# A vision-transformer tower in two stages: image 0's pixels loaded ahead of all weights, and the second stage begun inside the end of the first, with the expert gate computed in two turns

## What was changed

1. The DMA queue issues image 0's pixels first, then the token weights and the qkv weights, then image 1's pixels, and only then the 24 pieces of the projection weights. Before, image 0 came behind the token and qkv weights and image 1 behind the projection weights.
2. The gate is computed in two turns. The first is for images 0 to 60 (`EARLY`), inside the end of the first stage, the second for all 64 (only 61 to 63 are taken from it) during steps 2 to 5 of the second stage. So its softmax's Exp stands between Gelus on ScalarE.
3. The loads of the second stage's first images no longer wait for the last saves. They wait for all but the last saves, and `first_product` and Gelu of image 0 stand ahead of the last image's `turn_y2` and `high_y2`. The second stage's buffers begin at `after_weights`, over the first stage's pixel buffers, and image 0's second product takes other PSUM banks.
4. The expert weights are split earlier in the lists, and some small steps of the unrolled end change places with their neighbours on each engine.

```diff
-        used[0] = after_shared
+        used[0] = after_weights
         w1_sel = [take(128, 2, NKC, FF, dt=F16) for _ in range(2)]
...
+        assert used[0] <= after_pixels
...
+        y_bank = ((bank[3], X), (Y, W))
+        EARLY = B - 3
+        GATE_STEPS = 10
...
@@ SyncE: the start
+            first = Image(sp, 0, 0)
+            load_x(first, 0)
             sp.dma_start(tok_gam, tokGamma).then_inc(tok_in, 16)
             sp.dma_start(tok_raw, tokW).then_inc(tok_in, 16)
             sp.dma_start(tok_bet, tokBeta).then_inc(tok_in, 16)
 
             def step(im):
                 load_x(im, 6)
-                if im.stands_at(-LEAD_IN):
-                    load_weights()
-                if im.stands_at(1 - LEAD_IN):
+                if im.stands_at(-5):
                     load_later_weights()
...
-            for n in range(-LEAD_IN, 4):
+            load_weights()
+            for n in range(-5, 4):
                 step(Image(sp, n, n % 4))
...
@@ SyncE: the end of stage one
+            def load_first():
+                for s in range(2):
+                    sp.wait_ge(h1_saved[s], 16 * (B // 2 - 6))
+                    sp.wait_ge(y2_saved[s], 48 * (B // 2 - 6))
+                sp.wait_ge(patch_ready[1], B)
+                sp.wait_ge(square_sums_ready, B)
+                zero = Image(sp, 0, 0)
+                for d in range(2):
+                    load_normed(zero, d)
+                    load_h1(zero, d)
+                load_normed(zero, 2)
...
             save_h1(last, -5)
+            load_first()
+            save_y2(last, -5)
+            load_expert(1)
             save_h1(last, -4)
-            save_y2(last, -5)
             save_y2(last, -4)
             save_h1(last, -3)
-            load_expert(1)
+            save_y2(last, -3)
+            load_expert(2)
             save_h1(last, -2)
...
@@ ScalarE
+            def gate_exps(turn):
+                act.wait_ge(gate_step, GATE_STEPS * turn + 3)
+                n = (EARLY, B)[turn]
+                act.activation(g_exp[0:n], g_sub[0:n], ACT.Exp).then_inc(gate_exp, 1)
...
+            gate_exps(0)
             exps(last, 0, 11)
+            expert_high(2)
+            high_a(last, 0)
             norm_h1(last, -1)
-            high_a(last, 0)
             high_y2(last, -1)
-            expert_high(2)
             norm_h1(last, 0)
+            hidden_part(zero, 0, 0)
+            hidden_part(zero, 0, 1)
+            hidden_part(zero, 0, 2)
             high_y2(last, 0)
-            act.wait_ge(gate_step, 3)
-            act.activation(g_exp, g_sub, ACT.Exp).then_inc(gate_exp, 1)
...
             def step_2(im, more):
                 if more or im.index + 1 < B:
                     hidden(im, 1)
+                if im.stands_at(2):
+                    gate_exps(1)
...
@@ VectorE
+            gate_shift(0)
             residual(last, -1)
+            gate_choice(0)
+            turn_o(last, 0, 0)
             stats_h1(last, -1)
-            turn_o(last, 0, 0)
-            expert_low(1, 1)
             turn_o(last, 0, 1)
+            gate_weight(0)
             turn_o(last, 0, 2)
             norm_attn(last, 0)
+            gate_known(0)
             low_a(last, 0)
+            expert_low(2, 0)
             turn_a(last, 0)
             low_y2(last, -1)
+            expert_low(2, 1)
             residual(last, 0)
             stats_h1(last, 0)
-            expert_low(2, 0)
-            expert_low(2, 1)
+            experts_done()
+            choose(zero, 0)
+            choose(zero, 1)
+            low_hidden_part(zero, 0, 0)
+            low_hidden_part(zero, 0, 1)
+            low_hidden_part(zero, 0, 2)
             low_y2(last, 0)
...
                 if more:
                     choose_w2(im, 2, ahead)
+                if im.stands_at(2):
+                    gate_shift(1)
+                    gate_choice(1)
+                if im.stands_at(3):
+                    gate_weight(1)
+                if im.stands_at(5):
+                    gate_known(1)
...
@@ TensorE
             project_mm(last, 0)
+            first_product(zero, 0, 0)
+            first_product(zero, 0, 1)
+            first_product(zero, 0, 2)
             turn_y2(last, 0)
-            pe.wait_ge(y2T_high, B)
-            pe.wait_ge(h1_ready, B)
-            for k in range(NKC):
-                if k == 0:
-                    pe.wait_ge(later_weights_in, LATER_WEIGHTS * 16)
-                last = pe.matmul(X[0:B, 0:E], gate_sum[k * TAIL:128, k], gate_w[k * TAIL:128, k], start=(k == 0), stop=(k == NKC - 1))
-            last.then_inc(logits_ready, 1)
...
             def step_2(im, more):
                 for m in range(3):
                     if more or im.index + 1 < B:
                         first_product(im, 1, m)
                     second_product(im, m)
+                if im.stands_at(2):
+                    gate_logits(1)
+                if im.stands_at(4):
+                    gate_spread(1)
```

More of the change, by code:

```diff
@@ L343, in over_images_2 @@
         def over_images_2(engine, step):
[L345 to L348, removed]
+            for n in range(6):
+                step(Image(engine, n, n % 4), True)
+            with engine.Fori(0, TURNS_2 - 1) as turn:
+                for n in range(6, 10):
                     step(Image(engine, engine.snap(turn * 4 + n), n % 4), True)
@@ L1040, in _ @@
             exps(last, -3, 6)
+            square_x(last, 0)
             exps(last, -3, 7)
@@ L1094, in _ @@
             exps(last, -1, 10)
+            high_qk(last, 0, 1)
+            high_qk(last, 0, 0)
+            expert_high(1)
             exps(last, -1, 11)
@@ L1631, in _ @@
[L1631 to L1646, removed]
@@ new lines, in _ @@
+            residual(last, -6)
+            low_qk(last, -4, 0)
+            tokens(last, -3)
+            turn_o(last, -5, 0)
+            queries(last, -4, 0)
+            stats_h1(last, -6)
+            queries(last, -4, 1)
+            low_y(last, -3)
+            stats_tokens(last, -3)
+            sum_qk(last, -3, 0)
+            turn_o(last, -5, 1)
+            sum_qk(last, -3, 1)
+            root_qk(last, -3, 0)
+            root_qk(last, -3, 1)
+            turn_o(last, -5, 2)
+            root_qk(last, -3, 2)
@@ new lines, in _ @@
+            norm_attn(last, -5)
+            root_qk(last, -3, 3)
+            root_qk(last, -3, 4)
+            root_qk(last, -3, 5)
+            root_qk(last, -3, 6)
+            root_qk(last, -3, 7)
+            low_a(last, -5)
+            root_qk(last, -3, 8)
+            turn_a(last, -5)
+            root_qk(last, -3, 9)
+            root_qk(last, -3, 10)
+            norm_qk(last, -3, 1)
+            norm_qk(last, -3, 0)
+            low_y2(last, -6)
+            low_qk(last, -3, 1)
+            token_stats(last, -2)
@@ new lines, in _ @@
+            low_qk(last, -3, 0)
+            residual(last, -5)
+            tokens(last, -2)
+            queries(last, -3, 0)
+            turn_o(last, -4, 0)
+            stats_h1(last, -5)
+            stats_tokens(last, -2)
+            turn_o(last, -4, 1)
+            low_y(last, -2)
+            queries(last, -3, 1)
+            expert_low(0, 0)
+            sum_qk(last, -2, 0)
+            turn_o(last, -4, 2)
+            sum_qk(last, -2, 1)
+            norm_attn(last, -4)
+            root_qk(last, -2, 0)
@@ new lines, in _ @@
+            root_qk(last, -2, 1)
+            root_qk(last, -2, 2)
+            root_qk(last, -2, 3)
+            root_qk(last, -2, 4)
+            root_qk(last, -2, 5)
+            root_qk(last, -2, 6)
+            root_qk(last, -2, 7)
+            low_a(last, -4)
+            root_qk(last, -2, 8)
+            root_qk(last, -2, 9)
+            root_qk(last, -2, 10)
+            turn_a(last, -4)
+            norm_qk(last, -2, 1)
+            norm_qk(last, -2, 0)
+            low_y2(last, -5)
+            token_stats(last, -1)
@@ new lines, in _ @@
+            low_qk(last, -2, 1)
+            low_qk(last, -2, 0)
+            tokens(last, -1)
+            residual(last, -4)
+            queries(last, -2, 0)
+            stats_tokens(last, -1)
+            turn_o(last, -3, 0)
+            stats_h1(last, -4)
+            low_y(last, -1)
+            turn_o(last, -3, 1)
+            queries(last, -2, 1)
+            expert_low(0, 1)
+            turn_o(last, -3, 2)
+            sum_qk(last, -1, 0)
+            norm_attn(last, -3)
+            sum_qk(last, -1, 1)
@@ new lines, in _ @@
+            root_qk(last, -1, 0)
+            root_qk(last, -1, 1)
+            root_qk(last, -1, 2)
+            low_a(last, -3)
+            root_qk(last, -1, 3)
+            root_qk(last, -1, 4)
+            root_qk(last, -1, 5)
+            root_qk(last, -1, 6)
+            root_qk(last, -1, 7)
+            turn_a(last, -3)
+            root_qk(last, -1, 8)
+            low_y2(last, -4)
+            root_qk(last, -1, 9)
+            root_qk(last, -1, 10)
+            token_stats(last, 0)
+            norm_qk(last, -1, 1)
@@ new lines, in _ @@
```

(166 more changed lines are left out.)

524 lines of the change are left out of this document (153 added, 371 removed).

## The program it belongs to

```python
# tokens: the image plus its four diagonal shifts by 8, in 16x16 patches, normalised, times W
x_cat = x + xp[:, :, :-s2, :-s2] + xp[:, :, :-s2, s2:] + xp[:, :, s2:, s2:] + xp[:, :, s2:, :-s2]
t = (t - mu) * rsqrt(var + EPS) * gamma + beta
h = einsum('bnp,dp->bnd', t, W) + b
# attention: 12 heads of 16, q and k normalised
h = h + attention(layernorm(h)) @ proj_weight.T
# feed-forward: for each image one expert of three, chosen by the gate
x = layernorm(h)
scores = softmax(mean(x, axis=1) @ Wg.T, axis=-1)
_, idx = top_k(scores, 1)
y = gelu(x @ W1[e] + b1[e], approximate=False) @ W2[e] + b2[e]     # e = idx of the image
h = h + y * scores[e]
```

## Where the time went without the edit

| | |
|---|---|
| time, median of 3 | 1404.12 us (1402.84 to 1406.41) |
| profiled execution | 1406.41 us, span 1404.6 us |
| PE busy | 1311.6 us (93%) |
| DVE busy | 1149.2 us (82%) |
| ACT busy | 1032.0 us (73%) |
| POOL busy | 853.8 us (61%) |
| DMA | 142.66 MB, 102 GB/s |

### Profiler output for the unedited kernel

How to read it: one execution, slowest core, us unless ns; L and a number is a source line. 1 busy time by engine, 2 the same in 40 slices (tenths; PEclk the granted TensorE clock), 3 DMA queues, 4 the chain that set the end, 5 groups by cost and what they waited for, 6 DMA issues and landing times.

```text
span 1404.6 us, 44796 instructions
## 1 busy us (share of the span) xinstructions
PE 1311.6 (93%) x14888; PEld 1109.6 (79%) x14888; DVE 1149.2 (82%) x3391; ACT 1032.0 (73%) x2383; POOL 853.8 (61%) x914
## 2 busy tenths in 40 slices
PE   4878999999999999999999999998749999999998
PEld 3666777777777777877777777777549999999998
DVE  3677888888888888888888888889757777777776
ACT  1557888888888888888888888897735555555554
POOL 5979989889889888899898898974110000000000
PEclk9889999999999999999999999999759999999999
DMA  4344433423333333233333333310232333233232
GB/s 155 112 141 131 129 102 99 135 95 106 127 99 116 113 99 132 97 101 133 97 111 121 99 127 101 101 59 26 66 89 81 84 85 91 81 88 89 82 89 74
DMA packets 76575, 142.66 MB, mean 102 GB/s; under 512 B 10887, under 2 KB 59241, under 8 KB 76491
## 3 DMA queue, kind: packets, MB, share of 16 engines
q1 hardware_dynamic: 76524, 142.02, 32.4%
HBM read 109.86 MB, written 32.11 MB: 101 GB/s over the span
## 4 chain that ended last, share of the span: by engine, by line
PE 78%; DVE 8%; issue 3%; ACT 2%; POOL 2%; DMA 0%; DVEq 0%; SPq 0%; POOLq 0%; ACTq 0%
PE bank L1901 22%; PE bank L1931 14%; PE bank L2301 14%; PE bank L2031 10%; PE bank L1993 5%; PE bank L2045 5%; PE bank L2011 4%; PE bank L1954 3%; ACT arena L783 1%; PE bank L2058 1%; DVE bank L1330 1%; PE bank L1942 1%; DVE arena L1407 1%; DVE bank L1298 1%; DVE arena L1414 1%
## 5 line engine op out<-in xcount | busy, mean ns | idle before, releaser
L1901 PE MATMUL bank<-arena 128*128 128x196 f16 (+3 forms) x3200 | 384.7, 268 | 7.0 <-DMA arena<-y_scratch 3.4
L802 ACT ACTIVATE arena<-bank 98x392 f32<-98x392 f32 x768 | 339.2, 499 | 57.7 <-PE bank L2011 57.7
L1901 PEld LDWEIGHTS bank<-arena 128*128 128x128 f16 (+2 forms) x3200 | 298.1, 110 | 67.2 <-issue 42.3
L1931 PE MATMUL bank<-arena 128*98 128x193 f32 x1536 | 281.4, 332 | 28.1 <-ACT arena L783 21.6
L1931 PEld LDWEIGHTS bank<-arena 128*98 128x98 f32 x1536 | 244.0, 166 | 40.6 <-issue 39.7
L2301 PE MATMUL bank<-arena 128*98 128x192 f16 x2304 | 221.0, 246 | 0.0
L2301 PEld LDWEIGHTS bank<-arena 128*98 128x98 f16 x2304 | 198.8, 124 | 0.0
L546 POOL TENSOR_TENSOR arena<-arena 128x1260 f32<-128x1260 f32 x64 | 184.4, 2881 | 14.2 <-DMA arena<-in_own 14.2
L2031 PE MATMUL bank<-arena 98*32 98x196 f32 x3072 | 171.9, 342 | 7.0 <-DVE arena L1382 4.7
L1135 ACT ACTIVATE arena<-arena 128x392 f16<-128x392 f32 x192 | 101.8, 530 | 103.9 <-PE bank L2301 103.8
L565 POOL TENSOR_TENSOR arena<-arena 128x1176 f32<-128x1176 f32 x64 | 173.4, 2709 | 0.1
(11 more groups left out here) (119 smaller groups left out, 2193.1 us busy)
## 6 DMA issues: line engine op xcount, KB each, us to landing
arena<-in_opposite SPq DMA_DIRECT2D x64, 675.0 KB, 4.1
arena<-in_own SPq DMA_DIRECT2D x64, 588.0 KB, 5.2
h_scratch<-arena SPq DMA_DIRECT2D x64, 147.0 KB
arena<-h_scratch SPq DMA_DIRECT2D x64, 147.0 KB
out<-arena SPq DMA_DIRECT2D x64, 147.0 KB
y_scratch<-arena SPq DMA_DIRECT2D x128, 49.0 KB, 1.9
y_scratch<-arena SPq DMA_DIRECT2D x64, 98.0 KB, 2.1
arena<-y_scratch SPq DMA_DIRECT2D x64, 98.0 KB, 2.4
```

Of the source, the lines that this page charges most:

```text
L802: last = act.activation(prob[h], S[h % 4][0:T, 0:2 * G], ACT.Exp, scale=HD ** 0.5 / (S_QK * S_QK))
L1901: last = pe.matmul(dst, left(x_half, w_half, chunk, slice(0, rows)), right(x_half, w_half, chunk, slice(0, rows)), start=(n == 0), stop=(n ...
L1931: last = pe.matmul(X[0:T, j * (D + 1):(j + 1) * (D + 1)], xcat[s][:, c, j * T:(j + 1) * T], tok_full[:, c], start=(c == 0), stop=(c == CB ...
```

## Forecast, written ahead of the run

TensorE, busy 50.00 of 50 us in the second stage, was taken as the bound, so an earlier start there comes through to the end. -9 - 4.5 + 1.5 = -12 gave 1392 us, between 1385 and 1399.

## Measured

New time over old: 0.9951, so close to no change.

| | before | after |
|---|---|---|
| time, median of 5 | 1404.12 us (1402.56 to 1406.41) | 1397.49 us (1396.59 to 1399.27) |
| profiled span | 1404.6 us | 1397.5 us |

The ratio is 0.9951 (95% interval 0.994 to 0.9961): the change took 6.9 us off by the ratio, between 5.5 and 8.4, and 6.6 by the two medians. The profiled executions of both kernels are the slowest of their five (1406.41 and 1399.27 us), so differences of one or two us between traces are within what one kernel does from run to run.

A forecast was written before the change was run, and what follows sets the result against it.

The forecast's parts named there:

- The passage: Between the two stages: image 0's first product starts near 1033.5 us instead of 1043.59, about 10 us earlier, net 9 us.
- the third expert's split: On VectorE at the passage: the third expert's low halves stand partly ahead of the projection's end, put at 2 us.
- The start: First loads: with pixels first GpSimd starts 3.5 us earlier, image 1's wait mostly goes; of some 6 us, 4.5 for TensorE.
- the late weights: At the start: token weights come later with pixels first; cancelling the start was part of the slower case, about 1410 us.
- The second turn of the gate: In the second stage: two ScalarE table switches and about twelve small VectorE operations, within engines with slack; costs 1.5 us.

## Review

### Why the prediction was right, and which terms were mis-sized

The changed kernel took 1397.49 us for 1404.12 (ratio 0.9951). The forecast was 1392, with 1385 to 1399, and 0.90 for faster. The direction and the range hold; the gain is 6.6 us by the medians where 12 were forecast. The main cause of the gain is that the second stage begins inside the end of the first, which brings it forward by 9.2 us.

**The passage, forecast at -9: 9.2 measured, the main cause of the gain.** The forecast said that the first product of the second stage would stand at 1033.5 us instead of 1043.59, ready as soon as statistics and the choice of weights follow the last projection. It started at 1033.38. That the two agree to 0.1 us is in part luck: the projection ended at 1029.2 us for the 1028.5 of the forecast, the expert work held the next step back by 0.6 us behind it and not by 2, and from there to the first product it took 3.6 us for 2.7. The first image left the second stage 10.7 us early, of which 1.5 are the start's: 9.2. With the old start put back and the passage and the gate alone, the kernel took 1401.11 us for 1405.02, 3.8 us less (2.2 to 5.2), its second gate turn included; the traces give 9.2 - 3.4 = 5.8 for the two. That the reload alone does not do it was tested: with only the reload of y2 moved ahead of the last saves the kernel took 1405.42 us for 1405.02, since the gate and the choice of weights ended only 0.6 us ahead of the reload in the kernel before. The gate moved alone was not tried.

**Within that term: the overlap and the end of the first stage.** The overlap saved 11.8 us between the last residual and the first finished image, and the last images of the first stage came 2.7 us late. The forecast allowed 2 us for the third expert's split on VectorE. About 1.1 of the 2.7 us is TensorE's clock: in the kernel before it was granted at 0.67 from 1010 to 1020 us, in the changed one at 0.50, and a run of the old order of steps that had 0.50 there too came 1.1 us late. The other 1.5 or so come with the new order of steps, and 1.2 of them are the third expert's split: VectorE stood level with the kernel before when it split attention's output of image 63 (1023.24 us for 1023.35) and 1.1 us late at its residual (1029.80 for 1028.68), with the two halves of that split between. All five profiled kernels with the new order lost these 1.2 us there, the two other ones with the old order nothing. So the forecast's 2 us were 1.2. With half of the second expert's split moved two steps later, behind `turn_a` of image 62, nothing was gained (1399.39 us, ratio 0.9957 for 0.9951).

**The start, forecast at -4.5: this is the step that failed.** The forecast expected GpSimd to begin 3.5 us earlier and image 1's wait of 3.50 us mostly to go, and of these 6 us it counted 4.5 for TensorE. GpSimd began 6.3 us earlier and its wait for image 1 was 0.15 us, but at image 0's residual TensorE's lead was 1.5 us, and it stayed there up to image 57, since from then on an image takes the same 14.8 us in both kernels. With the start changed alone the kernel took 1402.35 us for 1404.53, 2.4 us less (1.1 to 3.7). What failed is the overlap: the wait that ended at 20.62 us was GpSimd's in the kernel before, but with GpSimd early another path took its place. The bytes of the pixels now stand before the token weights, VectorE's first product on them moved from 5.39 to 8.58 us, the copy behind it took 2.29 us for 0.47, TensorE's sums of the token and qkv weights ran from 12.88 us instead of 7.40, and image 0's patches followed them without a gap at 19.46, 4.2 us after GpSimd's passes had ended (15.26). With the three loads of the token weights back in front of the pixels, GpSimd began 4.9 us later than in the changed kernel and the patches still began at 19.21; that kernel took 1393.51 us for 1404.53 (ratio 0.992). The forecast named the late weights, and subtracted too little for them. They are not the whole loss: image 0's tokens still came 3.0 us early (30.05 for 33.01) and its residual 1.5. Between 30 and 80 us the granted clock was 0.81 in the changed kernel and 0.90 in the kernel before, which may be the rest; it was not isolated, and four kernels with this same start had 1.0 to 2.7 us at that residual. Nor is all of the gain of the token weights in front the order of loads: its tokens of image 0 came only 0.6 us earlier than the changed kernel's, and in its profiled execution some 4 us of the lead at the end of the first stage stand where the clock differed. Its other three executions, at a lower mean clock (0.975 to 0.977 for 0.979), took the same time within 1.4 us, so this division of its gain is not shown.

**The second turn of the gate, forecast at +1.5: 3.4.** Without it (images 61 to 63 using the choice of 58 to 60) the lead of 11.8 us at image 0 was still 11.7 at the last image, while the changed kernel lost 3.4 us between images 0 and 7. By the times, 1395.44 us without the turn for 1397.49 with it, it is 2.1 us. The forecast priced it as work on engines with slack: VectorE was busy 38.94 of 50 us, ScalarE 27.89. The slack is there, but not at the place. The gate's dozen operations stand in VectorE's order ahead of copies of the next weights, and TensorE waited for that copy three times in the stretch:

```profile
PE bank L1963 <- DVE arena L1693: 1.8, 3, 0.8
```

This is the line of the waits of TensorE from 1050 to 1095 us in the changed kernel (us in total, times, longest), and it is the only wait that this view lists there; without the second turn it lists none. VectorE itself stood idle for 0.79, 0.68 and 1.10 us right ahead of the three late copies; what it waited for there is not shown. The gate's own products on TensorE (0.48 and 0.56 us) come on top, 2.8 us of the 3.4 in all. TensorE, busy all the time behind that, gets no such microsecond back: the lead was 7.4 us at image 7 and 7.1 at the last image.

ScalarE's two table switches took 1.28 us each, with 2.08 us between them in which it waited for VectorE. The Trainium skill, in "ScalarE: Activation LUTs", section "What ACT_TABLE_LOAD costs", states about 1.28 us for the load, which these rows agree with, and a drain of 1.38 us beside it, which they do not show: the Gelu behind the second load began at 1060.48, 1.29 us after the load had begun at 1059.19. By the page's 2.66 us the two switches would be an estimated 5.3 us of ScalarE; the measurement has 2.6.

**The sum.** -9.2 for the passage, -1.5 for the start and +3.4 for the second turn give -7.3, and the profiled spans differ by 7.1 us. The prediction erred by 3.0 us on the start and 1.9 on the second turn. By the times of the kernel with the start changed alone, 2.4 us (1.1 to 3.7), the error on the start is about 2.

### What to carry to other kernels

Before a load is moved ahead, follow both operands of the first operation that it feeds: what one queue brings earlier for one, it brings later for the other. Slack of an engine that works through one ordered list is not where its busy share says it is: ask which of its operations the bottleneck engine waits for, and put new work behind that one, not before it. And before two waits that end within a microsecond of each other are attacked one by one, note that removing the later one alone gives only their difference (here 0.6 us, where the whole edit took 11.8 off the same stretch).

### What the runs showed of the hardware that was not expected

**The granted clock goes with 4 us in a stretch of 30, and the same code does not always get it.** In the thin end of the first stage the granted clock of TensorE (1.00 is its level of 2.4 GHz, 0.50 that of 1.2) fell to 0.50 shortly before 1000 us in every profiled execution, while TensorE was busy 5.7 of 10 us in both kernels (990 to 1000). In four kernels' profiles it stayed there until the second stage's dense products had run for some microseconds; in the kernel before and the one with only the start put back it rose for about 3 us (0.59 and 0.53 on the mean from 1000 to 1020 us); in two it was 0.76 there, and 16 of the products of attention's weights with the values took 0.87 us for 1.53. The Trainium skill, in "TensorE: Matmul & The Clock Gate", Part 1, says that the default state is the throttled one, that activity releases it, and that the number of slow products varies from run to run of one kernel with the gate's phase at its start. The profiles agree with the last as far as they go: three kernels with the same code up to image 57, one execution of each, had a lead of 0.7, 1.6 and 2.5 us there, and at image 0's residual already 1.0, 1.5 and 2.7, with a granted clock of 0.82, 0.81 and 0.84 from 30 to 80 us. What decides it for one run was not tried.

**A copy on VectorE took 2.29 us for 0.47 beside GpSimd.** The copy of 128x588 fp32 in SBUF (L1185) took 0.47 us before GpSimd's passes began and 2.29 us when it fell into one of them, which itself took 3.14 us instead of 2.15:

```profile
9.27 3.14 POOL L570 TENSOR_TENSOR arena<-arena 128x1176 f32<-128x1176 f32 x1
```

It ended 0.33 us after that pass had ended (12.74 for 12.41). It was 2.29 us in all four profiled kernels with the pixels first and 0.47 in all four with the token weights first, where no pass of GpSimd ran beside it. The Trainium skill, in "GPSIMD Engine Reference", section "Architecture", says that GpSimd's SBUF ports are shared with VectorE; the two rows agree with it, but no run here isolates it.
